# First layer of a two-layer kernel: order of low parts, products, statistics and the last matmuls

### What does this kernel compute?

```python
query, keys, values = lin(h, Wq, bq), lin(h, Wk, bk), lin(h, Wv, bv)
qw = jnp.exp(lin(query, Wqa, bqa) * scale)
qw = qw / jnp.cumsum(qw, axis=1)
pooled_query = jnp.cumsum(qw * query, axis=1)
mixed_keys = pooled_query * keys
kw = jnp.exp(lin(mixed_keys, Wka, bka) * scale)
kw = kw / jnp.cumsum(kw, axis=1)
pooled_keys = jnp.cumsum(kw * mixed_keys, axis=1)
attention = pooled_keys * values

h = jax.nn.silu(gate) * up          # gate, up: xn @ lut[idx].T, 688 features
ffn = h @ lut[down_idx].T
```

### Which lines change?

On VectorE `product(1)` and `product(2)` go ahead of the scans `pool_up(0, 0, 0)` and `pool_up(0, 0, 1)`; the low parts of the mixed keys go ahead of a reciprocal in both halves; the four instructions of `statistics(0)` go ahead of `product(11)`. On ScalarE the high part of chunk 10 goes ahead of the SiLU of chunk 11. On TensorE the addition of the second half's attention goes between the down products of chunks 10 and 11. Nothing else is touched.

```diff
         down_chunk(2 * C0 - 2)
-        down_chunk(2 * C0 - 1)
         pe.wait_ge(attn_ok, NU)
         add_attention(1)
+        down_chunk(2 * C0 - 1)
...
         for g in range(2 * C0):
-            if g + 1 < 2 * C0:
+            if g + 1 < 2 * C0 - 1:
                 silu_of(g + 1)
             hidden_high(g)
+            if g + 1 == 2 * C0 - 1:
+                silu_of(g + 1)
...
         for c in range(KD):
             sum_up(0, 1, c)
+        product(1)
         pool_up(0, 0, 0)
-        product(1)
         reciprocal(0, 1, 0)
+        product(2)
         pool_up(0, 0, 1)
         for c in range(KD):
             times_pooled(WK, 0, c, mixed_ok)
-        product(2)
-        reciprocal(0, 1, 1)
         for c in range(KD):
             split_low(1, 0, c)
+        reciprocal(0, 1, 1)
         for c in range(KD):
             pool_up(0, 1, c)
...
             times_pooled(WK, 1, c, mixed_ok)
-        reciprocal(1, 0, 0)
         for c in range(KD):
             split_low(1, 1, c)
+        reciprocal(1, 0, 0)
         product(5)
...
         dve.wait_ge(x1_ok, TT // 2)
+        statistics(0, rows_ok)
         product(11)
-        statistics(0, rows_ok)
         dve.wait_ge(rows_ok, TT)
```

### What does the profiler show before the change?

One profiled execution on the slowest core, in us unless ns is written; L12 is line 12 of the kernel. 1 busy time (PEld: TensorE's weight loads), 2 busy tenths in 40 slices (PEclk: granted clock), 3 DMA queues, 4 the chain that ended last, 5 costly groups with the idle time before them and its releaser, 6 DMA issues.

```text
span 349.2 us, 5498 instructions; the slowest of 8 cores (343.0 to 349.2 us)
## 1 busy us (share of the span) xinstructions
PE 307.7 (88%) x1994; PEld 203.3 (58%) x1995; DVE 258.3 (74%) x409; ACT 185.0 (53%) x333; POOL 132.6 (38%) x120
## 2 busy tenths in 40 slices
PE   0856997896997999876999899999999999999995
PEld 0314664575776887775887787878773433333333
DVE  1899768989969699755938777777769999993013
ACT  2679466141352722233835533333368777977981
POOL 6000000699526475536847889664420000000000
PEclk9999699998999999989989999999999999999999
DMA  6953900089000000006649997200000000000001
GB/s 93 232 127 105 303 21 0 2 233 257 16 2 0 0 1 3 0 0 157 231 154 182 140 142 126 44 2 0 0 6 0 7 0 1 4 3 2 0 2 60
DMA packets 18756, 23.19 MB, mean 66 GB/s; under 512 B 3738, under 2 KB 14586, under 8 KB 18730
## 3 DMA queue, kind: packets, MB, share of 16 engines
q1 hardware_dynamic: 18730, 22.84, 28.6%
HBM read 18.46 MB, written 4.28 MB: 65 GB/s over the span
## 4 chain that ended last, share of the span: by engine, by line
PE 42%; DVE 6%; ACT 3%; DMA 2%; issue 2%; SPq 0%; ACTq 0%; DVEq 0%
PE ps L1649 9%; PE ps L1627 8%; PE ps L53 3%; PE ps L1546 3%; PE ps L55 3%; PE ps L54 3%; PE ps L1638 3%; DMA region<-in_b_o 2%; PE ps L1591 2%; PE ps L1595 2%; PE ps L1593 2%; ACT parts L1826 1%; DVE x_sb L2059 1%; DVE half_max L1938 1%; PE ps L1606 1%
## 5 line engine op out<-in xcount | busy, mean ns | idle before, releaser
L1826 ACT ACTIVATE parts<-ps 128x512 f32<-128x512 f32 x128 | 65.8, 608 | 11.6 <-PE ps L1627 11.3
L2028 DVE TENSOR_REDUCE half_max<-ps 128x1 f32<-128x512 f32 x86 | 53.2, 683 | 3.1 <-PE ps L1638 2.5
L1938 DVE TENSOR_REDUCE half_max<-ps 128x1 f32<-128x512 f32 x42 | 28.9, 689 | 15.5 <-PE ps L1546 15.5
L439 POOL TENSOR_TENSOR stage<-stage 128x512 f32<-128x512 f32 x8 | 13.9, 1758 | 61.9 <-DVE stage L889 61.9
L1649 PE MATMUL ps<-parts,v_sb 128*32 128x512 f32 x256 | 34.1, 604 | 0.4 <-ACT parts L1826 0.4
L492 PE MATMUL ps<-mask,table 128*32 128x464 bf16 (+2 forms) x432 | 26.2, 387 | 7.1 <-DVE mask L827 7.0
L827 DVE TENSOR_SCALAR mask<-region,entry 128x1856 bf16<-128x1856 bf16 (+2 forms) x36 | 26.5, 782 | 0.4 <-PE ps L492 0.2
L900 DVE RECIPROCAL stage<-stage 128x512 f32<-128x512 f32 x8 | 26.7, 3342 | 0.0
L53 PE MATMUL ps<-xt_hi,gu_hi 128*128 128x512 f32 (+2 forms) x56 | 24.3, 434 | 0.0
L1441 POOL TENSOR_TENSOR hid_parts<-qkv,hid_parts 128x512 fp32r<-128x512 f32 (+2 forms) x14 | 18.9, 1352 | 12.2 <-ACT hid_parts L1819 12.2
L1463 POOL TENSOR_TENSOR m_parts<-neg_max,zeros 128x32 fp32r<-128x32 f32 (+1 forms) x4 | 0.9, 236 | 58.8 <-DVE neg_max L2023 58.8
(11 more groups left out here) (262 smaller groups left out, 810.4 us busy)
## 6 DMA issues: line engine op xcount, KB each, us to landing
k_stack<-k_parts SPq DMA_DIRECT2D x24, 128.0 KB, 6.3
k_parts<-parts SPq DMA_DIRECT2D x4, 512.0 KB, 5.5
region<-in_gate_w SPq DMA_DIRECT2D x2, 704.0 KB, 8.0
region<-in_up_w SPq DMA_DIRECT2D x2, 704.0 KB, 7.5
dn<-in_down_w SPq DMA_DIRECT2D x1, 1408.0 KB, 10.4
x_sb<-in_x SPq DMA_DIRECT2D x2, 512.0 KB, 9.3
q_parts<-parts SPq DMA_DIRECT2D x2, 512.0 KB, 3.3
region<-idx_rows SPq DMA_DIRECT2D x1, 976.0 KB, 6.9
```

Of the source, the lines that this page charges most:

```text
L1826: act.activation(prob_slot(t, j), ps[:, score_bank(HG * t + j), :], ACT.Exp, scale=1.0 / HD ** 0.5).then_inc(exp_ok, 1)
L1938: dve.tensor_reduce(half_max[:, u // HU, c:c + 1], misc, AX.X, ALU.max, negate=True).then_inc(first_reduced, 1)
L2028: dve.tensor_reduce(half_max[:, g % 2, c:c + 1], ps[:, bank_of("reduce", g * HU + u), :], AX.X, ALU.max, negate=True).then_inc(reduced, 1)
```

### How long did it take before?

| what | value |
|---|---|
| time, median of 3 runs (lowest to highest) | 350.67 us (349.25 to 362.82) |
| time of the profiled execution | 350.89 us |
| its span on the slowest core | 349.2 us |
| TensorE busy | 307.7 us (88%) |
| VectorE busy | 258.3 us (74%) |
| ScalarE busy | 185.0 us (53%) |
| GpSimd busy | 132.6 us (38%) |
| last matmul of the first layer ends | 154.93 us after the span's start |

### What did the forecast say?

VectorE works almost without a gap from 72 us and the other engines hang on its order, so waits were counted: 1.8 (middle) + 3.5 (tail) = 5.3 us, 350.67 to 345.4 us, range 343.0 to 348.0.

### Faster or slower?

New time over old: 0.9876, so faster.

| | before | after |
|---|---|---|
| time, median of 5 runs | 350.67 us | 345.93 us |
| profiled execution | 350.89 us | 344.89 us |
| span of its slowest core | 349.2 us | 343.2 us |
| TensorE busy | 307.7 us | 306.9 us |
| VectorE busy | 258.3 us | 257.4 us |

The ratio of the times is 0.9876, with a 95% interval of 0.9827 to 0.9925: 1.2% faster, about 4.3 us, within 2%. Runs in which the cores of one die had a lower clock, such as one of 367.61 us, are left out of the ratio. Busy time is the same on every engine to within 1 us, so what went is waiting.

What follows compares the result with a forecast made beforehand.

Steps and rivals of the forecast that it cites:

- Tail, forecast at 3 to 4 us: First layer's end: TensorE's waits of 1.25 and 0.83 us for low parts go, with faster pace 3 to 4 us.
- The second half's keys: First layer's middle: low parts before the reciprocal remove TensorE's 2.16 us wait; VectorE's 3.01 us wait shrinks by about 1.8.
- all behind it to the tenth product moves with it: Behind VectorE's wait for the sixth down product: everything to the tenth product comes sooner by that wait's 1.8 us.
- The first half, forecast to lose 0.5 us: First layer's second half: reciprocal right before two scans, GpSimd's product (about 1.3 us) no longer hidden; 0.5 us lost.
- The short wait of TensorE that was to go there: First half's keys: low parts first remove a TensorE wait shorter than the second half's 2.16 us.
- The way to slower that was named: GpSimd's later weights hold scans 2 us per half, exponentials start later, tail's gain eaten: 353 us; chance of slower 0.03.
- the faster pace of a TensorE that doesn't pause: Tail: counted together with the two removed TensorE waits as 3 to 4 us, no size of its own.

### Why the prediction of 345.4 us was right, and where it missed

The kernel was forecast to come down by 5.3 us to 345.4 us and measured 345.93 us (ratio 0.9876, 0.9827 to 0.9925). The main cause is the first layer's tail, where TensorE no longer waits for the low parts of the last two hidden chunks. With the tail's three edits alone (chunk 10's high part ahead of chunk 11's SiLU, the attention added between the last two down products, the statistics ahead of the last product) the kernel took 345.84 us against 349.51 us (0.9899); with VectorE's new order in the middle of the layer alone it took 347.96 us (0.9957). The whole time doesn't tell the tail's edits alone from the full change; that the middle adds 1.1 us is read from the stretches of the layer.

The forecast was 1.8 us for the middle and 3.5 us for the tail; on cores that no lower clock delays, the new order brings 1.1 and 2.5 us. That the time still came within 0.6 us of the forecast is in part luck: part of the rest came with a lower clock on five cores before, and the kernel before itself took 350.67 us in five runs and 349.51 us in thirteen later ones.

- **Tail, forecast at 3 to 4 us: the mechanism holds, the size only on cores whose clock had fallen.** TensorE waited 1.25 us for the low part of chunk 10 and 0.83 us for that of chunk 11, and added the attention for some 2 us after that. From the first half's addition to the second layer it took 12.3 us and now takes 9.8 us, 2.5 us less, on cores at the full clock. The waits are 2.1 us of it. The other 0.4 us are, by an estimate, overlap that each wait cost: matmuls of gate and up products that last 0.39 us start 0.23 us apart, those of a down product that last 0.28 us start 0.12 us apart, and the first one behind a wait holds the next for 0.19 us. The forecast had read its rows on a core whose clock fell in the tail, where the addition took 2.48 us, and not 1.95; on the three cores of the profile before whose clock fell in the tail it took 13.9 us, 4.1 us more than after. Two of the edits need each other: with the addition put back to the end the tail takes 11.5 us, since TensorE waits 1.51 us for the last chunk; with the SiLU put back ahead of the high part of chunk 10 it takes 11.3 us, since TensorE waits 1.26 us for that chunk. With only one of the two the tail gains 0.8 or 1.0 us, with both 2.5 us: each takes one wait away, and what it gains is partly spent in the other.

- **The second half's keys: the wait went as forecast.** The low parts of the mixed keys were said to reach TensorE before it had finished the down products, and VectorE's later wait for the sixth down product to shrink by 1.8 us. TensorE's wait of 2.16 us went, and the end of VectorE's wait came 1.8 us sooner (49.0 to 47.2 us after VectorE's first reciprocal of 3.34 us in this stretch, at 71.69 us before and 71.27 after).

- **The step that missed: "all behind it to the tenth product moves with it".** This was said of the 1.8 us gained at VectorE's wait, but only 1.1 us of it were left at TensorE's addition of the first half's attention. The two scans right behind that wait took 3.21 us instead of 2.46 us, because VectorE now came to them while GpSimd was still subtracting the low part of chunk 6 (119.32 to 120.62 us); before it came a microsecond after that had ended. With that low part made earlier by one swap on ScalarE the scans took 2.46 us again, and 0.8 us came back (that addition 67.8 instead of 68.6 us after the same reciprocal). The Trainium skill's page "SBUF — State Buffer", in the section "Who interferes with whom", says that a VectorE instruction with two inputs in SBUF contends with a GpSimd instruction that reads SBUF. The trace agrees: beside the 0.95 us that GpSimd still had to run, the scans lost 0.75 us.

- **The first half, forecast to lose 0.5 us: held.** There too the low parts of the mixed keys went ahead of a reciprocal. The product of chunk 3 came 0.5 us later (27.9 instead of 27.3 us after the same reciprocal), since the moved reciprocal stood right in front of two scans, and the second of them waited 1.10 us for GpSimd's weight. With VectorE's order of the first half put back and all else changed, the stretch from that reciprocal to the second layer is 77.9 instead of 78.4 us. The short wait of TensorE that was to go there did go, but a wait of 3.20 us before a down product took its place: VectorE, which sets the pace there, had no idle time between 72 and 99 us, and the new order gave it 1.10 us of it. The product of chunk 2, moved forward, came 3.0 us sooner and earned nothing, as ScalarE made that chunk's high part 0.8 us later than before. Behind the new wait of 3.20 us the granted clock fell on all eight cores; in the changed kernel this delayed nothing behind it, but in four other kernels with the same wait it delayed some cores.

- **The way to slower that was named: half its size, in one half only.** GpSimd's weights were feared to hold the scans by 2 us in each half. They held one by 1.10 us in the first half and none in the second.

- **What stays open is the clock's share.** The order explains 3.6 us of the stretch from that reciprocal to the second layer (82.0 to 78.4 us); the ratio stands for about 4.3 us and the mean of the eight cores in the two profiles for 4.6 us (83.0 to 78.4 us), because five of eight cores before were delayed by another 1.55 us by a lower granted clock, and none after. The forecast had this only as the faster pace of a TensorE that doesn't pause, without a number of its own. That none was after is chance: the new order adds a place where the clock falls, behind the wait of 3.20 us, and in four other kernels here that have that wait 1, 1, 4 and 2 of the eight cores were delayed by it, by 0.85 to 1.4 us. Whether the new order prevents a fall in the tail is not shown. With VectorE's new order in the middle alone the two waits of the tail were still there, and no core's clock fell in it; with VectorE's order of the first half put back one core's fell in a tail without these waits.

### What carries over to other kernels?

At the end of a stage follow each last transfer through the engines, high part, low part and product, and put the one that the longest chain hangs on ahead of work that nobody waits for; then fill the wait that is left with work that was to come after it, since either edit alone gained 0.8 or 1.0 us here and both gained 2.5 us. Before an instruction of an engine without idle time is moved, see what ran beside it: it may have hidden another engine's work, as the low parts did GpSimd's weight. A result that comes sooner earns only what the next engine's program takes up sooner. An engine that comes earlier meets other neighbours, and a shift of 1.8 us need not arrive as 1.8 us.

### What did the runs show of the hardware?

The granted clock differs between the cores of one execution that run the same program. In the profile before it fell on cores 4 and 5 between 111 and 121 us, after TensorE's wait of 2.1 us for the low parts, and on cores 0, 2 and 7 in the tail; on cores 1, 3 and 6 it fell in neither, though TensorE waited as long there. Each fall delayed the core by about 1.55 us: one matmul of the projection behind the first wait took 0.63 us where it takes 0.39 us at full clock, and one of the last down product took 0.41 us in the tail where it takes 0.28 us at full clock.

In the changed kernel the clock fell elsewhere, on all eight cores, between 93 and 97 us, right after TensorE's wait of 3.20 us: its mean over these four microseconds is 0.57 to 0.83. With VectorE's order of the first half put back that wait is gone, and the mean is 1.00 on all eight. Five kernels here have the wait, 40 cores in all, and the clock fell on each. On 32 of them, among them all eight of the changed kernel, the slow matmuls ended by 27.6 us after VectorE's first long reciprocal, and nothing came later at the marks; on the other eight they went on to 29.2 us or later, and VectorE's addition of the first half's down products came 1.25 to 1.4 us later.

The windows of the trace before give, for cores 5 and 0, the window, its length, then busy time of TensorE, its weight loads, VectorE, ScalarE and GpSimd, and the granted clock as the third figure from the end (0.83 is a mean over a stretch partly at 1.2 and partly at 2.4 GHz):

```profile
111.00:121.00 10.00, 8.84 (x37) 7.25 (x38) 5.46 (x4) 6.22 (x8) 4.26 (x4) 0.83 0.00 0
```

```profile
147.00:157.00 10.00, 7.73 (x48) 7.18 (x48) 5.97 (x18) 4.39 (x7) 4.57 (x4) 0.83 0.01 0
```

After, core 0 at the same places; TensorE is busy throughout the first and 7.68 us of the second:

```profile
111.00:121.00 10.00, 10.00 (x52) 8.17 (x51) 8.95 (x7) 6.49 (x9) 5.11 (x4) 1.00 0.00 0
...
147.00:157.00 10.00, 7.68 (x52) 6.59 (x50) 6.80 (x22) 3.12 (x7) 7.62 (x5) 1.00 0.42 64
```
